# Writing k's high half on VectorE, behind the norm and ahead of q's halves

## What was changed

k's high half is no longer two ScalarE copies before or behind the second exponentials. It is two VectorE copies between the norm and q's high half. The wait for the zeroed buffer moves with it. GpSimd, the queue and TensorE keep their order.

```diff
@@ ScalarE
-            def k_high(s):
-                act.wait_ge(S["norm_done"], s.done())
-                wait(act, S["kT_done"], s.done(1, 32))
-                for a in range(2):
-                    last = nc.scalar.activation(kz_rows(0, a), k32(a), ACT.Copy)
-                last.then_inc(S["hi_k"], 1)
...
-                if filling(s.back(1)):
-                    run(k_high, s.back(1))
                 run(exps, s.back(2), 1)
-                if not filling(s.back(1)):
-                    run(k_high, s.back(1))
...
-            act.wait_ge(S["kz_zeroed"], 1)
@@ VectorE
+            def k_high(s):
+                dve.wait_ge(S["norm_done"], s.done())
+                wait(dve, S["kT_done"], s.done(1, 32))
+                for a in range(2):
+                    last = v.tensor_copy(kz_rows(0, a), k32(a))
+                last.then_inc(S["hi_k"], 1)
...
                 run(qk_norm, s.back(1))
+                run(k_high, s.back(1))
                 run(q_high, s.back(1))
                 run(q_low, s.back(1))
...
+            dve.wait_ge(S["kz_zeroed"], 1)
```

## The program it belongs to

```python
q = _rmsnorm((layernorm(x) @ Wq.T) in 32 heads of 8)
k = _rmsnorm((context @ Wk.T) in 32 heads of 8)
attn = softmax(q @ k^T * 8 ** -0.5)
x = x + tanh(g_xattn) * (attn @ v)
h = layernorm(x)
x = x + tanh(g_ffn) * ((silu(h @ w_gate.T) * (h @ w_up.T)) @ w_down.T)
```

## Baseline

| what | value |
|---|---|
| median of 3 runs | 522.25 us (521.64 to 523.34) |
| the profiled execution's own time | 524.45 us |
| its span in the trace | 522.1 us |
| TensorE matmul busy | 472.0 us, 90% |
| VectorE busy | 338.7 us, 65% |
| GpSimd busy | 304.6 us, 58% |
| ScalarE busy | 271.7 us, 52% |
| mean granted TensorE clock | 0.95 of full speed |

### Profiler output for the unedited kernel

One profiled execution on the slowest core, in us unless ns is written; L12 is line 12 of the kernel. 1 busy time (PEld: TensorE's weight loads), 2 busy tenths in 40 slices (PEclk: granted clock), 3 DMA queues, 4 the chain that ended last, 5 costly groups with the idle time before them and its releaser, 6 DMA issues.

```text
span 522.1 us, 14538 instructions
## 1 busy us (share of the span) xinstructions
PE 472.0 (90%) x5504; PEld 402.9 (77%) x5504; DVE 338.7 (65%) x783; ACT 271.7 (52%) x586; POOL 304.6 (58%) x649
## 2 busy tenths in 40 slices
PE   3376567999999999999999999999999999979997
PEld 3365556877987898788978888878988798759887
DVE  5657755777577766677577857777587757634341
ACT  3456455566456645665466635665366546522340
POOL 1555755677466764778467745776567746612240
PEclk9657877999999999999999999999999999979999
DMA  7267544356453344544364444355464545220101
GB/s 221 42 158 167 100 84 83 68 76 83 83 101 74 71 85 103 83 82 81 64 121 82 73 80 99 59 82 83 82 114 71 82 82 93 41 33 1 40 0 41
DMA packets 117131, 42.58 MB, mean 82 GB/s; under 512 B 102992, under 2 KB 116304, under 8 KB 117072
## 3 DMA queue, kind: packets, MB, share of 16 engines
q1 hardware_dynamic: 112800, 37.50, 40.2%
q10 hardware_dynamic: 4272, 4.20, 2.4%
HBM read 12.32 MB, written 4.19 MB: 32 GB/s over the span
## 4 chain that ended last, share of the span: by engine, by line
PE 63%; DMA 9%; DVE 9%; SPq 6%; issue 5%; ACT 4%; POOL 3%; POOLq 0%; DVEq 0%; ACTq 0%
PE bank L315 18%; PE bank L317 16%; PE bank L316 16%; DMA kT<-kz 9%; PE bank L383 5%; PE bank L368 4%; SPq L282 4%; SPq L274 3%; DVE qk L643 2%; ACT hb L533 1%; PE bank L401 1%; DVE q L658 1%; PE bank L393 1%; DVE wup_lo L598 1%; PE bank L325 1%
## 5 line engine op out<-in xcount | busy, mean ns | idle before, releaser
L821 POOL TENSOR_TENSOR h_lo<-hb,h_hi 128x512 fp32r<-128x512 f32 x64 | 82.4, 1287 | 67.8 <-ACT h_hi L537 67.8
L315 PE MATMUL bank<-yT_hi,wup_hi 128*128 128x512 f32 x256 | 106.4, 416 | 0.0
L317 PE MATMUL bank<-yT_hi,wup_lo 128*128 128x512 f32 x256 | 102.4, 400 | 0.0
L316 PE MATMUL bank<-yT_lo,wup_hi 128*128 128x512 f32 x256 | 102.3, 400 | 0.0
L483 ACT ACTIVATE p<-bank 128x512 f32<-128x512 f32 x128 | 69.3, 596 | 30.8 <-PE bank L368 29.8
L315 PE MATMUL bank<-wdn_hi,h_hi 128*128 128x256 f32 x256 | 74.2, 290 | 0.1
L714 DVE SCALAR_TENSOR_TENSOR hb<-hb,bank 128x512 f32<-128x512 f32 x64 | 44.0, 687 | 46.4 <-ACT hb L533 46.1
L317 PE MATMUL bank<-wdn_hi,h_lo 128*128 128x256 f32 x256 | 71.9, 281 | 0.0
L316 PE MATMUL bank<-wdn_lo,h_hi 128*128 128x256 f32 x256 | 71.8, 280 | 0.0
L812 POOL TENSOR_TENSOR kz<-qk,kz 128x256 f16<-128x256 f32 x64 | 47.4, 760 | 41.6 <-ACT kz L516 41.6
L315 PE MATMUL bank<-wqkv_hi,tT_hi 128*128 128x256 f32 x192 | 62.0, 323 | 5.7 <-DVE tT_lo L621 4.3
(11 more groups left out here) (69 smaller groups left out, 982.7 us busy)
## 6 DMA issues: line engine op xcount, KB each, us to landing
xbuf<-x SPq DMA_DIRECT2D x32, 128.0 KB, 2.1
cbuf<-ctx_in SPq DMA_DIRECT2D x32, 128.0 KB, 2.2
out<-obuf ACTq DMA_DIRECT2D x7, 512.0 KB, 2.9
stage<-w_up SPq DMA_DIRECT2D x4, 512.0 KB, 4.7
kT<-kz SPq DMA_TRANSPOSE x64, 4.4
stage<-w_down SPq DMA_DIRECT2D x2, 512.0 KB, 4.9
stage<-w_qkv SPq DMA_DIRECT2D x2, 384.0 KB, 3.9
qT<-q SPq DMA_TRANSPOSE x32, 3.3
```

What stands on the lines that cost most here:

```text
L315: mm(o, lh, rh, start=first, stop=False)
L316: mm(o, lh, rl, start=False, stop=False)
L317: return mm(o, ll, rh, start=False, stop=last)
L821: g.tensor_tensor(h_lo[:, c, :], hb[:, c % 3, :], h_hi[:, c, :].bitcast(F32), ALU.subtract).then_inc(S["h_lo_done"], 1)
```

## Forecast, written ahead of the run

TensorE, busy 90% of the span, was taken to bound the kernel, stopping mid-kernel for k's transposed copy. Terms +5, +2.5, +2 and -2 us gave about +7.5 us: 529.5 us, between 525 and 534 us.

## On the chip

New time over old: 1.036, so slower.

The kernel got slower. It takes 541.88 us in the median of 4 runs (537.2 to 544.84) against 522.8 us before (a fourth run of the kernel before raised its median from 522.25 us); the ratio is 1.036, with a 95% interval of 1.0278 to 1.0442. The profiled execution took 543.42 us, with a span of 541.2 us. VectorE's busy time rose from 338.7 to 354.8 us and ScalarE's fell from 271.7 to 251.2 us; TensorE's hardly moved over the whole span (472.0 to 473.6 us), so most of the 19 us is TensorE waiting.

A forecast was written before the change was run, and what follows sets the result against it.

The forecast's parts named there:

- It is q's halves that decide when k's transpose is issued: Where the chain to k's transposed copy binds, q's halves decide k's issue, because the queue takes q's transpose first.
- TensorE stops at each pair's first scores: Middle of the kernel: TensorE waits there until k's transposed copy has landed, 8 named waits, 4.6 us in all.
- Two casts of half size take 0.55 us: VectorE, ahead of q's cast: two 128x256 copies of k estimated between 0.44 and 0.6 us, say 0.55 us.
- Nine pairs pay in full and ten pay 0.2 to 0.3 us: Pairs already waiting on the chain pay 0.55 us each, +5 us; pairs close to it add +2.5 us.
- what the filling pairs give back, 2 us: Filling pairs: ScalarE loses its kz write ahead of the exponentials; three slots give up to 0.72 us each, -2 us.
- what they and the last pairs lose, 2 us: The last pairs and the filling pairs whose scores wait for k add about 2 us.
- The forecast's other side, 516 us: K's low half on GpSimd releases k's transpose: 0.2 us won in some 20 pairs; faster by over 0.3%, chance 0.06.

## Review

### Why the prediction was wrong

**The direction was right, the size was not.** The prediction said slower, 529.5 us between 525 and 534 us; the kernel takes 541.88 us. The main cause of the measured loss is that VectorE's two casts of k stand ahead of q's halves and so hold back q's transpose, which goes first on the transfer queue: from the norm's start to its issue it went from 2.04 to 2.80 us, 0.41 us by the casts and 0.35 us because q's subtraction then starts behind one of GpSimd and takes longer. With q's halves put first again, k's casts still on VectorE behind them, and 48 one-column memsets ahead of VectorE's loop that keep it clear of stalls, the kernel took 1.0046 of the time before; with k's casts first and the same memsets it took 1.0276. That is 2.3%, 12 us of the 19.

**"It is q's halves that decide when k's transpose is issued" held, and more than that.** The wait for k's transposed copy before the first scores, 4.6 us in 8 pieces between 85 and 440 us, became 16.5 us in 15 pieces. Even with k's own transpose issued late (3.85 us behind the norm's start instead of 3.32 us), the time was nearly that of before (1.0046) as soon as q's was issued early. That TensorE stops at each pair's first scores, as the prediction begins, was too much: 8 waits in that stretch are a third of its pairs.

**"Two casts of half size take 0.55 us" was the cost of the copies alone, and that was too high: they hold q back by 0.41 us.** The step that failed is the price per pair: it reckoned with the casts alone and took every other instruction to keep its length. The change lets k's low half on GpSimd start ahead of q's low half on VectorE, where it had started behind it. q's subtraction went from 692 to 1043 ns, GpSimd's from 760 to 953 ns in the mean. With GpSimd's subtraction cut to 8 of 512 columns, q's was back at 692 ns and the ratio to the kernel before fell from 1.0276 to 1.0175. So the delay per pair was 0.76 us, not 0.55 us.

**"Nine pairs pay in full and ten pay 0.2 to 0.3 us" was mis-sized.** The near-ties had little slack. The changed kernel with the 48 memsets, so without stalls, lost 14.4 us (0.0276 of 521 us), where these two terms of the prediction came to 7.5 us. Between 85 and 440 us TensorE waited for k's copy 16.9 us in 16 pieces there, against 4.6 us in 8 before: 12.3 us more, 0.77 us for each pair that waits, the size of the full delay, with two single late transposes in it.

**Not seen at all: the code of VectorE's loop.** The change adds instructions to it and shifts it, and at each of its two turns VectorE then stood idle for 4.35 us and more, with 21 instead of 11 packets on the queue that fetches instructions. The prediction had no term for it. The kernel before, with nothing but 20 one-column memsets added at the start of VectorE's program, showed the same stall and the same 21 packets and took 1.0113 of its time, 5.9 us. The changed kernel shifted by 48 memsets showed neither and took 538.56 us, 1.0276 instead of 1.036. Code loading is thus some 4 to 6 us of the 19. The Trainium skill, page "Runtime: NRT & Kernel Launch", section "Instruction fetch mechanics", says that a taken branch to a place outside the two pages that the engine holds must wait for a fetch. The traces agree; where the page borders fall in this stream no run shows.

**TensorE's clock was not seen either.** In the profiled execution of the changed kernel the granted clock fell to half twice, for 3.4 us each, right behind waits for k's copy of 2.46 and 1.83 us, and TensorE's busy time between pair 6 and pair 31 rose by 3.7 us. With the 48 memsets it fell once there, behind a wait of 1.89 us; with q's halves first, not at all. So a part of what the waits cost is counted in slower matmuls, within the parts above and not beside them. Which waits bring a fall no run isolates: the kernel before with its 20 memsets had one of 1.86 us and no fall behind it.

**That what the filling pairs give back, 2 us, and what they and the last pairs lose, 2 us, balance came out in the sum, by luck.** Up to pair 6's norm the change took 1.6 us longer, behind pair 31's 1.4 us less: the fill gave nothing back, although its second exponentials start 1.5 us earlier, and the end did not lose. Neither difference is firm: the granted clock was 0.82 against 0.76 in the fill and 0.98 against 0.95 at the end, and the kernel before with 20 memsets, the same work, reached pair 6's norm 1.3 us sooner than without.

**The forecast's other side, 516 us because k's low half would be ready sooner,** found no room. In the changed kernel GpSimd finished k's low half 3.26 us behind the norm's start against 3.12 us before in most pairs: the earlier start was lost to the longer subtraction, and the queue was not free for it before 4.07 us.

What stays open: in two pairs of the changed kernel with the 48 memsets the queue issued k's transpose 1.3 to 1.5 us later than elsewhere; no run isolated why. The parts (12, 4 to 6, and the rest of about 2 us) rest on ratios whose intervals reach 2 to 5 us to either side.

### What to carry to other kernels

When transfers share a queue, the operand of the first one in the queue is the urgent one: what is put ahead of it delays all that stand behind it, even if it prepares the second one earlier. Before moving work between engines, look also at what it will then start ahead of: an operation brought forward on GpSimd can lengthen one of VectorE on the critical chain. And a change that adds instructions to a loop can cost at its turns for the place of the code alone; a few idle memsets ahead of the loop tell this apart.

### What the runs showed of the hardware that was not expected

Twenty memsets of one column, in a wait at the start, made the unchanged kernel 1.1% slower (1.0069 to 1.0157), by a stall of 3.7 to 4.8 us at each turn of the same loop. VectorE's subtraction of 128x512 took 692 ns where it started ahead of GpSimd's subtraction of 128x256, though the two overlapped, and 1043 ns where it started behind it, with hardly any spread (1037 to 1047 ns over 32). And a wait of TensorE of 2.46 us was followed by 3.4 us at half the clock, in which its 128x512 matmuls took 0.63 instead of 0.40 us.
